# Fused transformer stack on eight cores: bias rows on one partition, residual sums in PSUM, scores in four row groups, idle products moved

## Chip, cores and metric

The kernel runs on all 8 cores of one Trainium2 chip. Every core runs the same program on its own batch element, so nothing is exchanged. The metric is the device time in microseconds of the slowest core.

## What is computed

Per core, x is 128 tokens x 128 features, and it passes through three conditioned transformer layers (self-attention, cross-attention, MLP, with 16 heads of 8 features) and a last layer of prototypes and three experts. Cut to what matters:

```python
h = layernorm(x) * (1 + scale(cond)) + shift(cond)
q, k, v = h @ Wq + bq, ctx_or_h @ Wk + bk, ctx_or_h @ Wv + bv
o = softmax(q @ k.T / sqrt(8), masked) @ v        # layer 1: 64-token windows, and top-16 of 77 keys
x = x + gate(cond) * (o @ Wo + bo)                # the residual of an attention
x = x + gate(cond) * (act(h @ W1 + b1) @ W2 + b2) # the residual of an MLP
# last layer: router softmax over 3 experts, a gate vector, output = x + sigmoid(gate) * mixture
```

## The kernel before

The order of the work is written out by hand: the program of each engine loops over eleven phases, SELF, CROSS, GELU, WINDOW, TOP, GLU, ROPE, CROSS, GELUT, PROTO, EXPERTS (numbers 0 to 10), and semaphores tie the engines together. All data stays in SBUF; one tile of 128x128 is the whole state.

One attention phase runs so. VectorE (DVE) takes the statistics of X (`statistics`, L1145), GpSimd (POOL) raises the variance to the power -0.5 (L474), DVE writes XN (L1154), TensorE (PE) transposes it (`transpose_xn`, L859), DVE applies scale and shift and writes HT (L1172; a plain copy in phase 1). PE projects keys, queries and values (`project`, L871 to L889). DVE copies the keys four times, each with the mask of one head position (KM, L1220 and L1219). ScalarE (ACT) copies the queries in four chunks of 32 rows into QZ, whose other rows are zero (`copy_q`, L585), and PE multiplies all 128 rows of a chunk with KM into one PSUM bank per chunk of four heads (`scores`, L938; L935 in WINDOW). In ROPE, POOL writes the four chunks (`rope_sums`, L537). DVE takes maxima (L1292), ACT the exponentials (L624 by head, L628 for a chunk that DVE has shifted, L1298). PE transposes the weights (L956, L963), ACT and DVE copy them, PE multiplies with the values (L987), and DVE normalises (ON). PE transposes ON (L997), ACT copies it (L660), PE applies the output weight into bank BY (`project_out`, L1003), and DVE adds it to X, or to XP = X plus bias row, which POOL made before (`with_bias`, L511; `residual`, L1390). An MLP phase has fc1 (L1009, L1011), an activation on ACT (L668) and fc2 (L1017) into BY.

The setup of later layers is put between phases: `setup_cols` (L756), `setup_kv` (L763 to L767), `setup_qk` (L838, products of 32 rows in four row groups), and `setup_rows` (L850, L853), which makes the gates as rows. In phase 0 `setup_rows` comes after the transposes of two score chunks and waits for the rest of layer 0's weights (`loaded["w0"]`); in phases 3 and 6 it comes between the transpose of XN and the projections. DVE reads it in `read_rows` (L1233, L1212) and adds there the bias rows of ROWS_BC, which one DMA spreads over all 128 partitions (`loaded["rows"]`, which also counts the router's bias; the wait is for both). `convert_masks` (L1261 to L1267) stands in DVE's order before the keys of phase 0, and waits for all three masks. Every time the table of ACT's functions changes, `preload` does it ahead (L572).

`idle` issues products of zeros (L738), of 128x512 in bf16, in numbers set by the table IDLE. The DMA queue of the inputs is SyncE's (SP), in the order of L443 to L457; X comes by ACT's.

## Time and profile before

| | us |
|---|---|
| runs of the kernel | 132.77, 132.99, 133.38 (median 132.99) |
| the profiled execution, span of its slowest core (core 1) | 132.1 |
| its other cores | 125.1 to 130.8 |
| busy in core 1: PE, DVE, ACT, POOL | 111.6, 78.9, 61.7, 24.2 |

The profile tells the profiled execution's own time as the span from the first to the last instruction of each core, and it is that of the slowest. It was one execution; the median of the other runs lies 0.9 us above its span. A busy PE holds its idle products too (24.4 us in core 1). Times below are from the start of a core's span.

### The profile page before, as it was taken

To read this page: it belongs to the slowest core of one execution; us is meant where nothing else is said; L and a number is where in the kernel's file an instruction comes from. 1 tells how busy PE (TensorE), PEld (TensorE's weight loads), DVE (VectorE), ACT (ScalarE), POOL (GpSimd) and SP (SyncE) were. 2 spreads that over 40 slices of the span, in tenths; PEclk is the share of its full clock that TensorE was granted. 3 is DMA by queue.
4 is the path that set the end of the run, shared out by engine and by line. 5 is a ranking of instruction groups with operands and counts; after the bars stand their busy time and mean duration, and the time that the engine had idled before them with its cause. 6 is when DMAs were issued, how large, how long until landed. Compare 5 with 4: busy or idle time off the path is not lost.

```text
span 132.1 us, 2189 instructions; the slowest of 8 cores (125.1 to 132.1 us)
## 1 busy us (share of the span) xinstructions
PE 111.6 (85%) x738; PEld 69.0 (52%) x738; DVE 78.9 (60%) x322; ACT 61.7 (47%) x184; POOL 24.2 (18%) x46
## 2 busy tenths in 40 slices
PE   7799709999988997899966989967998998897991
PEld 2366405656654473565213556653465654585970
DVE  6568334245836378546999546747874684464362
ACT  4569500045862849303609451820970095471740
POOL 5100017110002209020082004018500100201000
PEclk9999975556999999999999999999999999999998
DMA  4698399999000000000000000000000000000000
GB/s 90 127 250 293 90 344 304 350 348 385 37 0 0 5 0 0 0 0 5 0 2 0 0 0 0 5 0 0 0 0 0 7 0 2 2 0 0 5 0 20
DMA packets 2032, 8.83 MB, mean 67 GB/s; under 512 B 612, under 2 KB 1380, under 8 KB 1380
## 3 DMA queue, kind: packets, MB, share of 16 engines
q1 hardware_dynamic: 1876, 8.62, 20.6%
q8 instruction: 6, 0.10, 0.3%
q10 hardware_dynamic: 144, 0.07, 0.2%
q14 instruction: 6, 0.05, 0.1%
HBM read 8.61 MB, written 0.07 MB: 66 GB/s over the span
## 4 chain that ended last, share of the span: by engine, by line
PE 27%; issue 20%; DVE 10%; ACT 6%; POOL 5%; POOLq 1%; DVEq 0%; ACTq 0%
PE PS L1025 2%; PE PS L738 2%; DVE left_a L1311 2%; PE PS L1017 2%; PE PS L1009 2%; PE PS L1058 1%; DVE top8a L1305 1%; ACT E L638 1%; ACT E L624 1%; ACT PT L645 1%; PE PS L859 1%; DVE left_b L1324 1%; POOL rstd L474 1%; POOL QZ L537 1%; ACT QZ L585 1%
## 5 line engine op out<-in xcount | busy, mean ns | idle before, releaser
L738 PE MATMUL PS<-zero_b 128*128 128x512 bf16 x70 | 24.4, 435 | 2.4 <-POOL zero_b L464 0.9
L624 ACT ACTIVATE E<-PS,MX 128x128 f32<-128x128 f32 (+2 forms) x48 | 12.0, 366 | 10.4 <-DVE MX L1292 10.3
L474 POOL TENSOR_TENSOR rstd<-var_eps,minus_half 128x1 f32<-128x1 f32 x10 | 5.5, 551 | 60.7 <-DVE var_eps L1149 60.7
L1292 DVE TENSOR_REDUCE MX<-PS 128x4 f32<-128x512 f32 (+2 forms) x20 | 11.0, 551 | 6.5 <-PE PS L938 6.1
L738 PEld LDWEIGHTS PS<-zero_b 128*128 128x128 bf16 x70 | 7.7, 126 | 10.7 <-issue 3.7
L585 ACT ACTIVATE QZ<-PS,FIRST 32x128 f32<-32x128 f32 x15 | 5.4, 359 | 15.1 <-PE PS L869 10.7
L956 PE MATMUL PS<-FIRST,E 128*77 128x128 f32 (+1 forms) x66 | 10.3, 282 | 2.3 <-ACT E L624 1.5
L956 PEld LDWEIGHTS PS<-FIRST,E 128*77 128x77 f32 (+1 forms) x66 | 7.4, 144 | 7.0 <-ACT E L624 4.1
L572 ACT ACT_TABLE_LOAD x8 | 10.3, 1283 | 0.1
L993 PE MATMUL PS<-FIRST,OT 128*128 128x128 f32 x24 | 5.1, 319 | 3.9 <-DVE OT L1348 3.9
L938 PE MATMUL PS<-KM,QZ 128*128 128x512 f32 (+1 forms) x18 | 7.4, 555 | 1.2 <-DVE KM L1219 0.9
L1154 DVE TENSOR_SCALAR XN<-X,mean_var,rstd 128x128 f32<-128x128 f32 x10 | 3.8, 383 | 6.7 <-POOL rstd L474 6.7
L1390 DVE TENSOR_TENSOR X<-XP,PS 128x128 f32<-128x128 f32 x7 | 2.0, 287 | 9.3 <-PE PS L1003 6.2
L660 ACT ACTIVATE ONT<-PS 128x128 f32<-128x128 f32 (+2 forms) x7 | 1.7, 262 | 12.0 <-PE PS L997 12.0
L645 ACT ACTIVATE PT<-PS 77x512 f32<-77x512 f32 (+2 forms) x10 | 5.9, 594 | 1.6 <-PE PS L956 1.6
L993 PEld LDWEIGHTS PS<-FIRST,OT 128*128 128x128 f32 x24 | 2.9, 149 | 5.8 <-DVE OT L1348 4.1
L938 PE MATMUL PS<-KMC,QZ 128*128 128x308 f32 x14 | 5.8, 572 | 0.0
L859 PE MATMUL PS<-FIRST,XN 128*128 128x128 f32 x10 | 3.3, 332 | 2.6 <-DVE XN L1154 2.5
L938 PEld LDWEIGHTS PS<-KM,QZ 128*128 128x128 f32 x18 | 3.3, 189 | 4.3 <-issue 2.2
L1344 DVE COPY PT<-PS 128x512 f32<-128x512 f32 (+2 forms) x8 | 4.9, 618 | 1.0 <-PE PS L956 0.9
L638 ACT ACTIVATE E<-PS,MX 128x77 f32<-128x77 f32 x16 | 3.9, 326 | 2.8 <-DVE left_a L1311 2.7
L1172 DVE TENSOR_SCALAR HT<-PS,PRM 128x128 f32<-128x128 f32 (+2 forms) x9 | 3.5, 394 | 2.9 <-PE PS L859 2.9
(231 smaller groups left out, 234.4 us busy)
## 6 DMA issues: line engine op xcount, KB each, us to landing
W<-in_w SPq DMA_DIRECT2D x1, 2052.5 KB, 27.6
W<-in_w SPq DMA_DIRECT2D x1, 1920.0 KB, 18.8
W<-in_w SPq DMA_DIRECT2D x1, 1600.0 KB, 21.9
W<-in_w SPq DMA_DIRECT2D x1, 1088.0 KB, 8.3
ROWS_BC<-in_rows SPq DMA_DIRECT2D x1, 1088.0 KB, 12.2
W<-in_w SPq DMA_DIRECT2D x1, 192.0 KB, 4.2
W<-in_w SPq DMA_DIRECT2D x1, 128.0 KB, 3.3
TABLES<-in_tables SPq DMA_DIRECT2D x1, 128.0 KB, 18.3
```

Of the source, the lines that this page charges most:

```text
L474: pool.tensor_tensor(rstd[:, :], var_eps[:, :], minus_half[:, :], ALU.pow).then_inc(rstd_done.sem, 1)
L572: act.activation(table_probe[:, 3 + p:4 + p], table_probe[:, 0:1], func)
L585: ins = act.activation(QZ[lo:hi, c, :], PS[lo:hi, BQ, 0:P], ACT.Identity, bias=vcol(l, "q" if kind in CTX else "qkv", 0, 1, lo, hi))
L624: ins = act.activation(dst[:, j, :], bank(c, j * n, j * n + n), ACT.Exp, bias=MX[:, c, j:j + 1])
L638: ins = act.activation(E1[:, c, j, :], bank(c, j * NC, j * NC + NC), ACT.Exp, bias=MX[:, c, j:j + 1])
L645: act.activation(dst, src, ACT.Copy).then_inc(pt_ready[c].sem, 1)
L738: pe.matmul(bank(at, 0, 512), zero_b[:, :].broadcast_to([P, P]), zero_b[:, :].broadcast_to([P, 512]), start=True, stop=True)
L938: ins = pe.matmul(bank(c, h0 * n, h1 * n), QZ[:, c, :], keys_of(p)[:, h0:h1, 0:n], start=kind not in (CROSS, ROPE), stop=True)
L956: ins = pe.transpose(bank(BT[c], j * P, j * P + P, n), E[:, c, j, 0:n], ident)
L993: pe.transpose(bank(c, P, 2 * P), OT[:, c, :], ident).then_inc(ot_done.sem, 1)
L1292: dve.tensor_reduce(MX[:, c, :], bank(c, 0, CH * n).rearrange("p (h k) -> p h k", h=CH), AX.X, ALU.max, negate=True).then_inc(max_done.sem, 1)
L1344: dve.tensor_copy(dst, src).then_inc(pt_ready[c].sem, 1)
```

## The change

- The bias rows are one row of 2179 numbers on one partition (ROWS1), with the router's bias at its end. The DMA that spread 1088 KB over 128 partitions and the one for the router are gone.
- The masks of the keys are spread over 128 partitions instead, so that four row groups can each read one.
- The sum x + bias + product is made in PSUM: `carry_x` multiplies X by the identity into BY, `add_bias` a row of ones with the bias row, and the output weight or fc2 adds to it. `residual`, `with_bias` and XP are gone; `statistics` reads BY, and ACT copies BY to X (`save_x`), for which `normalise` waits.
- The gates' biases are added the same way in `setup_rows`, by a product of the ones with one row; so are the router's and the output gate's in the last layer, whose DVE additions go.
- The queries are one tile QT, copied once. The scores use 32 rows of QT and KM each, so the four chunks lie in four row groups; in SELF and WINDOW the first half of the heads goes through all chunks before the second half.
- Idle products: 9 instead of 8 at the start, one before and three (instead of one) after the first transpose, fewer around phases 1, 2 and 4, and 3 or 5 behind the scores of the softmax phases, which wait for what DVE reads from their bank. The one in the output projection gives its place to the bias where there is one.
- ACT's table loads for an MLP and for what follows it come after `save_x`.

The inputs' DMAs on SP; before:

```order
L445 DMA W0<-in_w0 128x384
L446 DMA key_mask_u<-in_key_mask0 1x77
L447 DMA key_mask_u<-in_key_mask2 1x77
L448 DMA self_mask_u<-in_self_mask 128x128
L449 DMA W0<-in_w0 128x2176
L450 DMA ROWS_BC<-in_rows 128x2176
L452 DMA CT<-in_ctx 128x77
```

and now, where the row and two spread masks stand ahead of the third mask and of W:

```order
L448 DMA W0<-in_w0 128x384
L449 DMA ROWS1<-in_rows 1x2179
L450 DMA key_mask_u<-in_key_mask0 128x77
L451 DMA key_mask_u<-in_key_mask2 128x77
L452 DMA self_mask_u<-in_self_mask 128x128
L453 DMA W0<-in_w0 128x2176
```

PE in phase 3 (WINDOW), from the transpose of XN to the first scores; before:

```order
L859 MATMUL PS<-FIRST,XN 128x128 [waits xn_ready]
L850 MATMUL PS<-W1,silu_cond 128x384
L853 MATMUL PS<-W1,FIRST 128x128
L871 MATMUL PS<-HT,W1 128x128 [waits h_ready]
L876 MATMUL PS<-HT,W1 128x128
L885 MATMUL PS<-W1,HT 64x64 x4
L738 MATMUL PS<-zero_b 128x512 [waits qk_ready]
L935 MATMUL PS<-KM,QZ 64x128 [waits km_ready,qz_ready]
L935 MATMUL PS<-KM,QZ 64x128
L935 MATMUL PS<-KM,QZ 64x128 [waits km_ready]
```

and now:

```order
L840 MATMUL PS<-FIRST,XN 128x128 [waits xn_ready]
L830 MATMUL PS<-W1,silu_cond 128x384
L832 MATMUL PS<-ROWS1,ones_f 128x384
L835 MATMUL PS<-W1,FIRST 1x128
L852 MATMUL PS<-HT,W1 128x128 [waits h_ready]
L857 MATMUL PS<-HT,W1 128x128
L866 MATMUL PS<-W1,HT 64x64 x4
L906 MATMUL PS<-KM,QT 64x128 [waits km_ready,q_ready,qk_ready]
L906 MATMUL PS<-KM,QT 64x128 x7
L906 MATMUL PS<-KM,QT 64x128 [waits km_ready]
L906 MATMUL PS<-KM,QT 64x128 x7
```

One product, L832, stands between L830 and the projections; the idle product ahead of the scores is gone, and each chunk is in 4 products of its own row group, half by half.

DVE from the last part of ON in phase 0 to the normalisation of phase 1; before (from the residual on):

```order
L1390 TENSOR_TENSOR X<-XP,PS 128x128 [waits y_done,xp_ready]
L1145 BN_STATS stats<-X 128x6 [waits x_updated]
L1147 BN_AGGR mean_var<-stats 128x2 [waits stats_done]
L1149 TENSOR_SCALAR var_eps<-mean_var 128x1 [waits aggr_done]
L1154 TENSOR_SCALAR XN<-X,mean_var,rstd 128x128 [waits rstd_done]
```

and now:

```order
L1393 TENSOR_TENSOR ON<-PS,rsum 128x32 [waits ot_done,last_rsum_ready]
L1169 BN_STATS stats<-PS 128x6 [waits y_done]
L1171 BN_AGGR mean_var<-stats 128x2 [waits stats_done]
L1173 TENSOR_SCALAR var_eps<-mean_var 128x1 [waits aggr_done]
L1180 TENSOR_SCALAR XN<-X,mean_var,rstd 128x128 [waits rstd_done,x_saved]
```

The statistics wait for the product itself, and XN waits for the copy on ACT besides.

The core of the diff:

```diff
-IDLE = {"start": 8, "norm": {1: 4, 2: 4, 3: 4, 4: 5, 5: 2, 6: 1, 7: 1, 8: 1}, "modulate": 1,
-        "keys": {WINDOW: 1}, "search": 2}
+IDLE = {"start": 9, "cols": 1, "norm": {1: 3, 2: 1, 3: 4, 4: 4, 5: 2, 6: 1, 7: 1, 8: 1}, "modulate": {0: 3},
+        "maxima": {SELF: 5, CROSS: 3, WINDOW: 5, TOP: 0, ROPE: 5}, "search": 2}
+OPENED_EARLY = (2,)
...
-            sp.dma_start(key_mask_u[:, 0, :], key_mask0).then_inc(loaded["masks"], 16)
-            sp.dma_start(key_mask_u[:, 1, :], key_mask2).then_inc(loaded["masks"], 16)
+            sp.dma_start(ROWS1[:, :], rows).then_inc(loaded["rows"], 16)
+            sp.dma_start(key_mask_u[:, 0, :], key_mask0.partition_broadcast(P)).then_inc(loaded["masks"], 16)
+            sp.dma_start(key_mask_u[:, 1, :], key_mask2.partition_broadcast(P)).then_inc(loaded["masks"], 16)
...
-            sp.dma_start(ROWS_BC[:, :, :].rearrange("p r d -> p (r d)"), rows.partition_broadcast(P)).then_inc(
-                loaded["rows"], 16)
-            sp.dma_start(router_b[:, :], router_row.partition_broadcast(P)).then_inc(loaded["rows"], 16)
...
+            def save_x(p):
+                act.wait_ge(stats_done.sem, stats_done.count(p))
+                act.activation(X[:, :], bank(BY, 0, P), ACT.Copy).then_inc(x_saved.sem, 1)
...
-                for c in range(qk_chunks(p), NCH):
-                    lo, hi = 32 * c, 32 * c + 32
-                        ins = act.activation(QZ[lo:hi, c, :], PS[lo:hi, BQ, 0:P], ACT.Identity,
+                act.activation(QT[:, :], bank(BQ, 0, P), ACT.Identity,
...
-                ins = pe.matmul(bank(BSET, 0, n), condition(l).broadcast_to([P, P]), w(l, "gates", 0, n), start=True,
-                                stop=True)
+                pe.matmul(bank(BSET, 0, n), condition(l).broadcast_to([P, P]), w(l, "gates", 0, n), start=True,
+                          stop=False)
+                ins = pe.matmul(bank(BSET, 0, n), ones_f[:, :], row(ROW[l, "g_ff" if l == 0 else "gates"], NGATES[l]),
+                                start=False, stop=True)
...
+            def scores_of_heads(p, c, h0, h1):
+                return pe.matmul(bank(c, h0 * n, h1 * n), QT[lo:lo + 32, :], keys_of(p)[lo:lo + 32, h0:h1, 0:n],
+                                 start=kind not in (CROSS, ROPE), stop=True)
...
+            def carry_x(p):
+                    pe.wait_ge(x_saved.sem, x_saved.count(p))
+                pe.matmul(bank(BY, 0, P), ident, X[:, :], start=True, stop=False)
+            def add_bias(p):
+                wait_setup(pe, bias_folded, p)
+                pe.matmul(bank(BY, 0, P), ones_f[:, :], row(out_bias(p)), start=False, stop=False)
...
             def project_out(p):
+                carry_x(p)
                 pe.wait_ge(on_ready.sem, on_ready.count(p, 2))
                 pe.transpose(bank(BON, 0, P), ON[:, :], ident).then_inc(onT_done.sem, 1)
-                idle(1, BX)
+                if out_bias(p) is None:
+                    idle(1, BX)
+                else:
+                    add_bias(p)
...
             def mlp(p):
+                if p not in OPENED_EARLY:
+                    carry_x(p)
+                    add_bias(p)
...
+                    dve.wait_ge(y_done.sem, y_done.count(p - 1))
+                    dve.bn_stats(stats[:, :], bank(BY, 0, P)).then_inc(stats_done.sem, 1)
...
+                pe.matmul(bank(BX, 0, P), ones_f[:, :], row(ROW[3, "gate2"]), start=True, stop=False)
                 pe.wait_ge(hidden_ready, 1)
-                pe.matmul(bank(BX, 0, P), HE[:, 0, :], w(3, "gate2"), start=True, stop=True).then_inc(gate2_done, 1)
+                pe.matmul(bank(BX, 0, P), HE[:, 0, :], w(3, "gate2"), start=False, stop=True).then_inc(gate2_done, 1)
```

## Rows read from the trace of the kernel before

**Rows 1.** Spans of cores 0 and 1, mean granted TensorE clock (1.000 is 2.4 GHz).
```profile
core 0: 125.1 us, clock 1.000
core 1: 132.1 us, clock 0.944
```

**Rows 2.** Timeline of core 1: start us, us, engine, line, operation [idle before].
```profile
18.70 0.42 DVE L1233 TENSOR_TENSOR GATES<-PS,ROWS_BC 128x256 f32<-128x256 f32 x1 [4.29 <-DMA router_b<-in_router_row]
```

**Rows 3.** The same place in the timeline of core 0.
```profile
15.73 0.41 DVE L1233 TENSOR_TENSOR GATES<-PS,ROWS_BC 128x256 f32<-128x256 f32 x1
```

**Rows 4.** Busy time by window, core 1; the granted clock is third from the end.
```profile
20.00:25.00 5.00, 4.89 (x20) 3.18 (x19) 2.12 (x10) 0.28 (x1) 2.75 (x5) 0.50 0.94 308
```

**Rows 5.** DMA issues of core 1: size, us from issue to landing.
```profile
W<-in_w SPq DMA_DIRECT2D x1, 1088.0 KB, 8.3
...
CT<-in_ctx SPq DMA_DIRECT2D x1, 38.5 KB, 12.0
...
router_b<-in_router_row SPq DMA_DIRECT2D x1, 1.5 KB, 13.9
```

**Rows 6.** Timeline of core 1, three DMA issues of SyncE.
```profile
3.30 0.43 SPq L449 DMA_DIRECT2D W<-in_w  x1
...
4.24 0.43 SPq L452 DMA_DIRECT2D CT<-in_ctx  x1
...
4.71 1.35 SPq L453 DMA_DIRECT2D router_b<-in_router_row  x1
```

**Rows 7.** Timeline of core 1, phase 0: keys, scores, first maxima, Exps, gate rows.
```profile
6.98 0.88 DVE L1220 SCALAR_TENSOR_TENSOR KM<-PS,FIRST 128x256 f32<-128x256 f32 x2
...
7.61 3.71 PE L938 MATMUL PS<-KM,QZ 128*128 128x256 f32 x10 [0.23 <-ACT QZ L585]
...
8.78 0.69 DVE L1292 TENSOR_REDUCE MX<-PS 128x4 f32<-128x512 f32 x1 [0.93 <-PE PS L938]
...
9.51 3.21 ACT L624 ACTIVATE E<-PS,MX 128x128 f32<-128x128 f32 x12 [0.49 <-DVE MX L1292]
...
12.23 0.60 PE L850 MATMUL PS<-W,silu_cond 128*128 128x256 f32 x2
```

**Rows 8.** The first maxima of phase 0 in the timeline of core 0.
```profile
10.19 0.69 DVE L1292 TENSOR_REDUCE MX<-PS 128x4 f32<-128x512 f32 x1 [1.90 <-PE PS L938]
```

**Rows 9.** Timeline of core 0, the boundary of phases 0 and 1.
```profile
19.32 0.29 DVE L1390 TENSOR_TENSOR X<-XP,PS 128x128 f32<-128x128 f32 x1 [1.41 <-PE PS L1003]
...
19.64 0.29 DVE L1145 BATCH_NORM_STATS2 stats<-X 128x6 f32<-128x128 f32 x1
...
21.41 0.33 PE L859 MATMUL PS<-FIRST,XN 128*128 128x128 f32 x1 [0.33 <-DVE XN L1154]
```

**Rows 10.** The page's group of the transposes of XN: busy, mean ns | idle before, releaser.
```profile
L859 PE MATMUL PS<-FIRST,XN 128*128 128x128 f32 x10 | 3.3, 332 | 2.6 <-DVE XN L1154 2.5
```

**Rows 11.** Chain that ended last, core 1: start us, us, what.
```profile
58.46 1.11 PE PS L738 x5
...
87.19 0.65 PE PS L850 x2
...
125.97 0.41 PE PS L1055 x2
```

**Rows 12.** Timeline of core 0, phase 6: projection, queries of POOL, head masks.
```profile
80.78 0.49 PE L871 MATMUL PS<-HT,W 128*128 128x128 f32 x2
...
82.48 2.16 POOL L537 TENSOR_TENSOR QZ<-rope_q 32x128 f32<-32x128 f32 x4 [2.98 <-DVE rope_q L1282]
82.64 1.17 DVE L1219 TENSOR_TENSOR KM<-k_roped,FIRST 128x256 f32<-128x256 f32 x2
```

**Rows 13.** Timeline of core 0, phase 3: first maxima, first Exps.
```profile
42.31 1.29 DVE L1292 TENSOR_REDUCE MX<-PS 128x4 f32<-128x256 f32 x3
...
43.12 1.74 ACT L624 ACTIVATE E<-PS,MX 128x64 f32<-128x64 f32 x8
```

**Rows 14.** Timeline of core 0: four 32-row products in four row groups.
```profile
77.68 0.80 PE L838 MATMUL PS<-KMC,W 32*128 32x308 f32 x8
```

More of the change, by code:

```diff
@@ L920, in scores @@
+            def scores(p):
+                kind, first = PHASES[p], qk_chunks(p)
+                if first:
                     pe.wait_ge(h_ready.sem, h_ready.count(p))
                     pe.wait_ge(qk_ready, qk_products(p))
-                    pe.matmul(bank(c, 0, CH * n), HT[:, :], QKC[:, c, :, :], start=False,
-                              stop=True).then_inc(s_done.sem, 1)
-                    return
-                pe.wait_ge(qz_ready.sem, qz_ready.count(p, c + 1))
-                if c == 0 and kind in CTX:
+                    for c in range(first):
+                        scores_of_keys(p, c)
+                    if first == NCH:
+                        return
+                pe.wait_ge(q_ready.sem, q_ready.count(p))
+                if kind in CTX:
@@ L940, in scores @@
-                ins.then_inc(s_done.sem, 1)
+                    for c in range(first, NCH):
+                        ins = scores_of_heads(p, c, h0, h1)
+                        if h1 == CH:
+                            ins.then_inc(s_done.sem, 1)
             def transposes(p, c):
@@ L1081, in _ @@
                         add_masks(p)
-                    idle(IDLE["keys"].get(kind, 0))
-                    for c in range(NCH):
-                        scores(p, c)
+                    scores(p)
+                    if IDLE["maxima"][kind]:
+                        for event in (cols_read, kv_read, vc_read, co_read):
+                            wait_setup(pe, event, p)
+                        wait_setup(pe, rows_read, p if p else -1)
+                        if p == PWEIGHTS_AT:
+                            pe.wait_ge(pweights_read, 1)
+                        idle(IDLE["maxima"][kind], BSET)
                     if kind == TOP:
@@ L1210, in add_bias_row @@
             def add_bias_row(l, name):
-                row = ROWS_BC[:, ROW[l, name], :]
-                return dve.tensor_tensor(row, bank(BSET, 384, 512), row, ALU.add)
+                bias = row(ROW[l, name])
+                return dve.tensor_tensor(bias, bank(BSET, 384, 512, 1), bias, ALU.add)
             def mask_heads(dst, keys, bias, n, h0=0, h1=CH):
```

193 lines of the change are left out of this document (81 added, 112 removed).

## The prediction

> **What bounds the kernel now.** I read the spans of the cores first, since the metric is the slowest of eight. Core 1 takes 132.1 us at a mean clock of 0.944, core 0 takes 125.1 us at 1.000 [rows 1]: one program, 7.0 us apart. The timeline shows where they part. In core 1 DVE stands 4.29 us before it reads the gate rows, released by the landing of the router's bias [rows 2]; in core 0 the same read starts at 15.73 without a wait [rows 3]. PE has nothing to do meanwhile, and after it core 1 runs at a granted clock of 0.50, that is 1.2 GHz, at 20 to 25 us [rows 4]. From that read to the end core 1 needs 132.1 - 18.70 = 113.4 us and core 0 125.1 - 15.73 = 109.4 us [rows 1 to 3]: 4.0 us are the price of the lower clock, beside the wait of 4.3.
>
> The chain of waits is broken there, and in the rest it walks through all engines: no engine is full, and a stage's time is the length of its chain. A term counts only where it lengthens that chain. A difference of 0.5% (0.66 us) is about what a measurement of this kernel can tell from no change.
>
> **1. The spread rows go: -8.3 us.** DVE's wait was for two transfers that now are one row, issued ahead of everything that is large. The wait of 4.3 us goes, and the clock's 4.0 us with it if PE then has work; the sum is 132.1 - 8.3 = 123.8. The bounds: the wait alone (-4.3) and both.
>
> **2. The masks and W come later: +1.0 us.** SP now issues the row and two spread masks ahead of the third mask and of W. An issue takes 0.43 us, and 1.35 us for the router's spread bias [rows 6]; I take 0.7 us later for W, which landed at 3.30 + 8.3 = 11.6 us, while PE took up its gate rows at 12.23 [rows 5 to 7]. So 0.6 us of delay are free, and then PE waits, in phase 0, with `setup_rows` ahead of the transposes of chunk 2. DVE's keys at 6.98 [rows 7] stand behind the conversion of the masks, so a late mask delays all of phase 0. The nearest row for 128 small packets is the router's bias in core 1: it landed at 4.71 + 13.9 = 18.6, against 4.24 + 12.0 = 16.2 for the context ahead of it, so 2.4 us [rows 5, 6]. That is the upper bound, twice: 4.8 us. In core 0 the same step was not waited for [rows 3], so the lower bound is 0. I take 1.0, near the lower end, because that row was taken in the stretch in which a broadcast of 1088 KB was still being read on all cores, and here nothing of the kind is ahead. By the Trainium skill, "DMA: Bandwidth & Descriptors", section "Why small descriptors are slow", a packet costs some three cycles of a bus beside its bytes; 16 packets a queue would then cost far under 0.1 us, and the sum would go by the issues alone. No run here shows it.
>
> **3. The residual leaves DVE: -2.1 us.** From the residual to the statistics are 19.64 - 19.32 = 0.32 us [rows 9], at nine boundaries 2.9 us: the statistics now wait for the product itself. ACT's copy to X runs beside the rest of the statistics and POOL's power (the transpose comes 1.8 us after the statistics start [rows 9], a copy takes 0.3 us), so XN's new wait costs nothing. But PE must be free for the transpose. It waited 2.5 us in all for XN at its ten transposes [rows 10], and not evenly: 0.33 us in rows 9, almost nothing at phases 3 and 4, where setup and idle products reach up to it. The bounds are 1.2 and 2.9; I take 2.1.
>
> **4. The gates' rows on PE: +1.7 us.** In phases 3 and 6 a product of one row (384 columns, fp32) goes in ahead of the projections. The full product of that width takes 0.65 us, which is 0.22 for 128 columns, and a one-row product of 128 columns takes 0.41 [rows 11], so I add 0.19: 0.84 each. PE is at its work there without a gap, for the first projection shows no wait [rows 12]; so both count. That PE has slack there would make it 0, the lower bound. In phase 0 the same product lies inside the delay of step 2.
>
> **5. Carry and bias: +0.3 and +0.4 us.** In the output projection the carry stands before ON is ready, and the bias in the idle product's place, during ACT's copy: nothing. In phases 5 and 8 both (0.22 + 0.41 us) stand behind an idle product in the window in which DVE writes HT; I take 0.15 each over the window (0 to 0.6). In phase 2 they stand ahead of the transpose, where three idle products went. In the last phase, where the chain runs through PE's products alone [rows 11], the row of the output gate adds 0.41.
>
> **6. One query tile and four row groups: -0.6 us.** Four products of 32 rows and 308 columns take 0.80 us together [rows 14]; phase 0's scores take 3.71 us for four chunks at full rows [rows 7]. So PE ends earlier by some 2.5 us. But the first maxima wait only for the first chunk, and then ACT's 12 exponentials follow on each other, 3.21 us from 9.51 on [rows 7]. They set the end in phases 0 and 6; DVE's maxima do in the CROSS phases. What is left: in phase 3 ACT starts its exponentials at 43.12, when the first maxima have been done since 42.31 + 0.43 = 42.74 [rows 13]; with one copy of the queries instead of four it starts 0.34 us earlier. In phase 6 POOL's four sums (2.16 us) ran beside DVE's head masks, 1.17 us instead of 0.88 in phase 0 [rows 7, 12]: -0.25. By the Trainium skill, "TensorEngine Tiling (Array Packing)", section "Theoretical Speedup", a contraction of 32 rows or fewer goes up to four times as fast; had the scores set the time, both phases would give back that 2.5 us, and the sum would be 5 us lower. The same page's section "PSUM Bottleneck" warns of what rows 7 show.
>
> **7. Idle products behind the scores: 0.** Five take 1.1 us at full clock [rows 11], less than PE gives back in step 6, and the first transposes wait for the Exps. At half clock they take 2.2 us, and still end about when the second chunk's Exps do.
>
> **Sum.** 132.1 - 8.3 + 1.0 - 2.1 + 1.7 + 0.7 - 0.6 = 124.5 us for a core that keeps its clock. The slowest of eight will not be that core: core 0, too, lost 10.19 - 8.78 = 1.4 us to slow products before its first maxima [rows 7, 8]. The nine products at the start and the three at the first transpose stand against just this loss; I keep half of it, 0.7. That gives 125.2 us of span, and with the 0.9 us by which the median of the runs stands above the profile's span, **126.1 us**.
>
> **Rivals.**
> - *The clock falls once more in phase 0.* PE waits for W or a mask after its scores are done early, and the slowest core pays between 1.4 [rows 7, 8] and 4.0 us (step 1). For it: PE has 2.5 us less work there. Against: five idle products follow. Middle value 2.7: 128.8 us.
> - *Setup and rows do not cost.* The one-row products of steps 4 and 5 fall into slack: -2.4, so 123.7 us. For it: PE waited 2.5 us at the transposes [rows 10]. Against: rows 11, 12.
> - *The row groups do not run at once.* Then in phase 0 the second half of chunk 0 comes behind three more half products of 0.43 us (+1.3 us), in phase 3 behind half as much (+0.6): 128.0 us. Against: rows 14.
> - *Slower: the spread masks choke the queue.* If each costs 2.8 us or more before the third mask lands, the keys of phase 0 start 5.6 + 0.7 us late, less 0.5 of slack; PE then stands idle over 5 us, the clock falls as in core 1, and the old wait is back under another name: 126.1 - 1.0 - 0.7 + 5.8 + 4.0 = 134.2 us. It is slower than before by over 0.5% from 2.6 us a mask on. For it: 2.4 us in rows 5 and 6. Against: core 0 had no such wait [rows 3].
>
> - *The scores set the time.* If phases 0 and 6 each gave back PE's 2.5 us, it would be 121.1 us. Against: the Exps of rows 7, which nothing shortens. This is what the skill's speedup of up to four times would bring.
>
> **Chances.** Forecast 0.54; clock falls again 0.21; rows cost nothing 0.13; row groups in turn 0.05; spread masks choke 0.05; scores set the time 0.02. The range of 123.2 to 129.3 leaves out the last two, and the far ends of the second and third. Faster by over 0.5% is 0.95 (all but the masks' case), the same 0.02 (its part with 2.2 to 2.6 us a mask), slower 0.03.
>
> **What the profile would show.** Step 1: no wait of DVE on a DMA at the gates, a landing of the row under 5 us, spans of all cores within 2 us and clocks over 0.98. Step 2: an idle time of up to 1 us before the mask conversion or before the gate product. Step 3: the statistics start under 0.1 us after the product's end. Step 4: the first projection of phases 3 and 6 starts 0.8 us after HT is done. Step 6: scores of phase 0 in under 1.5 us, the Exps as dense as before. A wait of DVE of several us on a mask, or a clock of 0.5 for more than 3 us in the slowest core, would make the forecast wrong.

## The result, and the profile after

The changed kernel takes 136.65 us (median of five runs, 135.51 to 137.01) against 132.99 for the kernel before beside it (131.17 to 136.67): ratio 1.036, 95% interval 1.025 to 1.048. It is slower, where 126.1 us was forecast, and the range (123.2 to 129.3) missed. The profiled execution took 135.51 us, its longest core 133.7. Executions come in a faster and a slower state, and this one counts as slow, as do six of the twelve profiled below; in the fast ones alone the main finding is the same (in phases 9 and 10, 18 of 24 cores lose the clock in kernels with three one-row products late in the program, and 0 of 24 in kernels without them).

The first view is again the list of cores, to be read against [rows 1].

```profile
core: us from the first to the last instruction, mean granted TensorE clock
core 0: 131.1 us, clock 0.958
core 1: 132.1 us, clock 0.933
core 2: 129.6 us, clock 0.967
core 3: 129.4 us, clock 0.966
core 4: 133.6 us, clock 0.921
core 5: 133.7 us, clock 0.929
core 6: 130.1 us, clock 0.945
core 7: 130.9 us, clock 0.974
```

No core is at full clock throughout now; before, core 0 was [rows 1]. Below, a *fall* is a stretch in which the granted clock drops from 1.00 to 0.50 (2.4 to 1.2 GHz) while the core is at work. What the change was made for did happen: core 5 reads its gates with no wait on a transfer (timeline of core 5, DVE), where core 1 stood 4.29 us [rows 2].

```profile
17.36 0.41 DVE L1257 COPY GATES<-PS 128x256 f32<-128x256 f32 x1
```

**A new wait ahead of the keys.** Timeline of core 7, DVE, then PE:

```profile
10.51 0.20 DVE L1283 TENSOR_SCALAR key_mask_b<-key_mask_u 128x77 bf16<-128x77 uint8 x1 [4.24 <-DMA self_mask_u<-in_self_mask]
...
11.00 0.87 DVE L1246 SCALAR_TENSOR_TENSOR KM<-PS,FIRST 128x256 f32<-128x256 f32 x2
...
6.87 0.39 PE L870 MATMUL PS<-W,HT 128*128 128x128 f32 x2
11.63 1.93 PE L909 MATMUL PS<-KM,QT 32*128 32x256 f32 x16 [4.37 <-DVE KM L1246]
13.48 1.03 PE L717 MATMUL PS<-zero_b 128*128 128x512 bf16 x2
```

The third mask, issued behind the two spread ones, holds DVE 4.24 us; the keys start at 11.00 instead of 6.98 [rows 7], PE stands idle 4.37 us, and its idle products then take about 0.5 us each: the clock fell at 11.85 us. The wait is 1.16 to 4.24 us in the eight cores, over 3 us in cores 1, 4 and 7, and these three are the ones that lose the clock there.

**Later falls.** Core 5 keeps its clock in phase 0 and loses it three times later. Windows of core 5 (columns: busy time and count of each engine, PEclk, DMA share, GB/s):

```profile
53.20:60.00 6.80, 6.80 (x20) 2.60 (x17) 2.40 (x13) 0.57 (x2) 0.00 (x0) 0.50 0.00 0
88.00:93.00 5.00, 3.29 (x20) 1.48 (x21) 4.11 (x8) 2.53 (x11) 2.48 (x4) 1.00 0.00 0
94.10:97.50 3.40, 3.40 (x39) 1.96 (x37) 1.87 (x5) 1.63 (x5) 0.00 (x0) 0.50 0.02 5
120.00:124.50 4.50, 4.46 (x39) 4.24 (x37) 1.83 (x10) 3.22 (x10) 0.00 (x0) 1.00 0.00 0
125.00:131.50 6.50, 5.82 (x19) 4.27 (x18) 1.83 (x8) 0.47 (x2) 0.00 (x0) 0.50 0.00 0
```

Ahead of the fall at 94.1 PE is busy 3.29 of 5 us, in phase 6, where the short scores leave gaps. Ahead of the one at 124.85 it is busy 4.46 of 4.50 us; so there it is not the profile's busy share that fell. Products of PE in phases 9 and 10 in core 0, which has its full clock there, and then in core 5:

```profile
118.26 0.38 PE L808 MATMUL PS<-ROWS,ones_f 1*128 1x3 f32 x2
118.57 0.49 PE L1038 MATMUL PS<-FIRST,W 128*128 128x128 f32 x2
118.90 0.27 PE L840 MATMUL PS<-FIRST,XN 128*128 128x128 f32 x1
119.67 0.45 PE L1043 MATMUL PS<-QK,HT 128*128 128x77 f32 x2 [0.50 <-DVE HT L1198]
...
124.19 0.48 PE L1065 MATMUL PS<-ROWS,ones_f 1*128 1x128 f32 x2
124.61 0.49 PE L1067 MATMUL PS<-W,HE 128*128 128x128 f32 x2
125.02 0.48 PE L1069 MATMUL PS<-BEO,ones_f 1*128 1x128 f32 x2
125.44 0.71 PE L1072 MATMUL PS<-E2O,HE 128*128 128x128 f32 x4
```

```profile
125.13 0.79 PE L1069 MATMUL PS<-BEO,ones_f 1*128 1x128 f32 x2
125.85 1.22 PE L1072 MATMUL PS<-E2O,HE 128*128 128x128 f32 x4
```

Three experts' rounds of 1.05 us each become 1.88. To place all this I take the length of each phase as the time from DVE's statistics of one to those of the next (the last reaches to DVE's last operation). "Full clock" is what cores without a fall in that phase show; in phase 0, where the waits differ from core to core, that is a range.

| phases | before, full clock | after, full clock | after, core 5 |
|---|---|---|---|
| 0 | 15.98 (core 0) to 17.26; all cores: to 19.65 | 16.50 to 17.23; all cores: to 20.32 | 17.07 |
| 1, 2, 3 | 12.60, 5.24, 12.77 | 12.18, 5.22, 13.24 | 12.19, 5.21, 13.24 |
| 4, 5 | 21.38, 6.55 | 21.10, 6.59 | 24.00, 6.59 |
| 6 | 16.36 | 16.70 | 17.94 |
| 7, 8 | 11.75, 5.35 | 11.48 to 11.58, 5.19 | 11.49, 5.20 |
| 9 and 10 | 11.50 in all cores | 12.44 (cores 0, 7) | 15.00 |

Six of eight cores take 14.4 to 15.0 us for phases 9 and 10, five lose the clock in phase 4 or 5 (before: core 2 alone), two in phase 6.

### The profile page after: what moved, and what is told of

It reads as the page before. It is cut to its first block, busy times and chain, and to the rows that moved or that the text cites. A ratio compares the mean times of both kernels' runs of the same rounds, so it can differ in the third digit from the quotient of the medians.

```text
span 133.7 us, 2298 instructions; the slowest of 8 cores (129.4 to 133.7 us)
## 1 busy us (share of the span) xinstructions
PE 115.3 (86%) x807; PEld 71.0 (53%) x807; DVE 75.0 (56%) x311; ACT 60.3 (45%) x182; POOL 19.2 (14%) x35
## 4 chain that ended last, share of the span: by engine, by line
PE 62%; DVE 16%; ACT 10%; DMA 4%; issue 3%; SPq 2%; POOL 0%; DVEq 0%; ACTq 0%
ACT E L600 7%; PE PS L717 5%; PE PS L978 4%; PE PS L947 4%; DMA self_mask_u<-in_self_mask 4%; PE PS L1038 4%; PE PS L909 3%; PE PS L1072 3%; PE PS L1030 3%; PE PS L899 2%; PE PS L1022 2%; PE PS L735 2%; PE PS L999 2%; PE PS L1013 2%; PE PS L954 2%
## 5 line engine op out<-in xcount | busy, mean ns | idle before, releaser
L717 PE MATMUL PS<-zero_b 128*128 128x512 bf16 x79 | 25.4, 426 | 3.1 <-POOL zero_b L465 0.9
L600 ACT ACTIVATE E<-PS,MX 128x128 f32<-128x128 f32 (+2 forms) x48 | 11.8, 369 | 12.5 <-DVE MX L1314 12.5
L717 PEld LDWEIGHTS PS<-zero_b 128*128 128x128 bf16 x79 | 7.5, 115 | 15.6 <-issue 5.7
L1314 DVE TENSOR_REDUCE MX<-PS 128x4 f32<-128x512 f32 (+2 forms) x20 | 10.1, 543 | 2.7 <-PE PS L909 2.4
L1169 DVE BATCH_NORM_STATS2 stats<-PS 128x6 f32<-128x128 f32 x9 | 2.7, 299 | 11.3 <-PE PS L1013 8.1
L556 ACT ACTIVATE X<-PS 128x128 f32<-128x128 f32 x9 | 2.5, 278 | 9.0 <-DVE stats L1169 9.0
L562 ACT ACTIVATE QT<-PS,FIRST 128x128 f32<-128x128 f32 x4 | 1.5, 367 | 11.1 <-PE PS L850 7.5
L626 ACT ACTIVATE PT<-PS 77x256 f32<-77x256 f32 (+2 forms) x12 | 3.8, 361 | 3.4 <-PE PS L954 3.0
L978 PE MATMUL PS<-PT,VC 77*32 77x128 f32 x96 | 4.7, 282 | 0.6 <-ACT PT L621 0.6
L909 PE MATMUL PS<-KM,QT 32*128 32x256 f32 (+1 forms) x24 | 2.3, 477 | 3.0 <-DVE KM L1246 2.3
L1370 DVE COPY OT<-PS 128x128 f32<-128x128 f32 x12 | 3.5, 289 | 1.7 <-PE PS L978 1.3
```

What stands on the lines that cost most here:

```text
L600: ins = act.activation(dst[:, j, :], bank(c, j * n, j * n + n), ACT.Exp, bias=MX[:, c, j:j + 1])
L717: pe.matmul(bank(at, 0, 512), zero_b[:, :].broadcast_to([P, P]), zero_b[:, :].broadcast_to([P, 512]), start=True, stop=True)
L909: return pe.matmul(bank(c, h0 * n, h1 * n), QT[lo:lo + 32, :], keys_of(p)[lo:lo + 32, h0:h1, 0:n], start=kind not in (CROSS, ROPE), stop=True)
L978: ins = pe.matmul(PS[32 * j:32 * j + 32, c, 0:P], vals[0:n, CH * c + j, :], PT[0:n, c, j, :], start=True, stop=True, skip_group_check=True)
L1314: dve.tensor_reduce(MX[:, c, :], bank(c, 0, CH * n).rearrange("p (h k) -> p h k", h=CH), AX.X, ALU.max, negate=True).then_inc(max_done.sem, 1)
```

## The experiments

Two theories stood after this. **Thin products:** a product that uses one row of the array counts for the clock as if PE stood still, and the spread masks are the wait of phase 0. **Gaps:** it is the idle time between products. Numbers of cores, here and in the table at the end of this section, are of one profiled execution each. Ratios are to the kernel before, run in the same batch, with their 95% interval; where there is none, the median of the kernel before in that batch is given.

### Phase 0: conversion behind the maxima

```diff
-                if p == 0:
-                    convert_masks()
                 if kind in (SELF, WINDOW):
                     own_keys(p)
...
                             subtract(p, c)
+                if p == 0:
+                    convert_masks()
```

> The changed kernel with one edit: DVE converts the three masks behind its maxima of phase 0, not ahead of the keys. Theory (the masks' landing delays phase 0 and lets the clock fall there): the keys of phase 0 start at about 7.0 us in every core instead of 9.2 to 11.2, no core has a granted clock under 1 between 10 and 17 us, and the statistics of phase 1 start at 19.6 to 20.5 in all cores; the later falls stay as they are, so the time is 136.65 less the spread of phase 0: 133 to 135 us. Rival (W, not the masks, is late in phase 0): the keys start early, but PE then waits for W at the gates' rows and phase 1 starts no earlier than now, 136 to 137 us.

134.21 us (132.54 to 137.02; the kernel before: 133.24). The keys start early, and four cores need 15.3 to 15.6 us for phase 0. But the other four lose the clock, at 14.3 to 15.5 us. Timeline of core 3, PE:

```profile
11.52 0.66 PE L947 MATMUL PS<-FIRST,E 128*128 128x128 f32 x4 [0.38 <-ACT E L600]
14.20 0.67 PE L830 MATMUL PS<-W,silu_cond 128*128 128x256 f32 x2 [2.02 <-issue]
```

In that core W, issued behind the three masks, landed 10.2 us after its issue. So both theories were partly right: the masks hold the keys, and behind them W is late.

### Phase 0: masks on four partitions

```diff
-            sp.dma_start(key_mask_u[:, 0, :], key_mask0.partition_broadcast(P)).then_inc(loaded["masks"], 16)
+            sp.dma_start(key_mask_u[0:P:32, 0, :], key_mask0.partition_broadcast(NCH)).then_inc(loaded["masks"], 16)
...
+                for lo in range(0, P, 32):
+                    ins = dve.tensor_scalar(key_mask_b[lo:lo + 1, 0, :], key_mask_u[lo:lo + 1, 0, :], REPLACED, 10.0,
```

> The changed kernel with the two key masks written to the four partitions that the products read, not to 128: eight small packets instead of 256; order of issue and place of the conversion unchanged, the conversion is eight one-row operations instead of two (about 0.6 us more on DVE). Theory (the spread masks hold up the third mask, as the prediction's slower rival has it): DVE's wait for the self mask, 2.2 us in core 5 and 3.0 to 4.2 in cores 1, 4 and 7 of the changed kernel, is under 1 us in all cores, and phase 0 is 1 to 2 us shorter. Rival (the third mask is late because it is issued behind 416 KB that eight cores read at once): the wait stays at 2 to 4 us less the 0.6 us of the conversion that now lies behind it, and phase 0 takes 0.5 us longer; time 136 to 138.

134.00 us (132.33 to 135.38, ten runs), ratio 1.003 (0.996 to 1.011). The slowest start of the conversion among eight cores is now 7.13 us, where it was 10.51; the longest wait is 1.10 us (core 0; this is core 4):

```profile
6.89 0.82 DVE L1284 TENSOR_SCALAR key_mask_b<-key_mask_u 1x77 bf16<-1x77 uint8 x4 [1.09 <-DMA self_mask_u<-in_self_mask]
```

Same issues in the same order, 8 packets for 256: it is the spreading that holds up the third mask, by 3.4 us from slowest core to slowest core. Phase 0 takes 16.7 to 17.6 us, with the longer conversion in it. The bound "under 1 us" was missed by 0.1. The wait isn't all there is to the falls of phase 0: cores 0, 4 and 5 still lose the clock at 10.6 us, for 3.4 us each, behind waits of 1.10, 1.09 and 0.32 us and 1.9 to 2.6 us in which PE stood idle ahead of the scores.

### Phase 0: masks behind W

```diff
-            sp.dma_start(key_mask_u[:, 0, :], key_mask0.partition_broadcast(P)).then_inc(loaded["masks"], 16)
-            sp.dma_start(key_mask_u[:, 1, :], key_mask2.partition_broadcast(P)).then_inc(loaded["masks"], 16)
-            sp.dma_start(self_mask_u[:, :], self_mask).then_inc(loaded["masks"], 16)
             sp.dma_start(W[0][:, W0_FIRST:], w_dram[0][:, W0_FIRST:]).then_inc(loaded["w0"], 16)
             sp.dma_start(CT[:, :], ctx_t).then_inc(loaded["context"], 16)
+            sp.dma_start(key_mask_u[:, 0, :], key_mask0.partition_broadcast(P)).then_inc(loaded["masks"], 16)
+            sp.dma_start(key_mask_u[:, 1, :], key_mask2.partition_broadcast(P)).then_inc(loaded["masks"], 16)
+            sp.dma_start(self_mask_u[:, :], self_mask).then_inc(loaded["masks"], 16)
...
                     norm_last(p)
+                    if p == 0:
+                        convert_masks()
```

> The changed kernel with the three masks' transfers issued behind W and the context, and their conversion behind the last normalisation of phase 0. With the conversion alone moved, the undisturbed cores had the statistics of phase 1 15.3 to 15.6 us after those of phase 0 instead of 16.5, and four cores lost clock at 14.3 to 15.5 us behind a wait of 2.0 us for W. Theory (W is the last thing that phase 0 waits for, and its three issues of delay cost a core its clock): W lands 1.2 us earlier, PE's wait for it is under 1 us in all cores, no clock falls ahead of 20 us, phase 0 takes 15.0 to 15.6 us in all, and the time is 131.5 to 134 us with the later falls as they are. Rival (the landing of W is set by all eight cores' reading, not by its issue): it lands when it did, up to three or four cores fall at 14 to 16 us, and the time is 134 us as before.

130.83 us (130.00 to 132.49, ten runs), ratio to before 0.991 (0.984 to 0.998). No clock falls ahead of 20 us; phase 0 takes 15.1 to 15.7 us in seven cores and 16.5 in one. That is 5.8 us less than the changed kernel, and 0.7 better than the best I expected; against the kernel before it is less than 2%. In the profiles the longest phase 0 shrinks from 20.3 to 16.5 us, 3.8 us; the rest of the 5.8 isn't placed. The later falls are nearly as they were: phases 9 and 10 take over 12.5 us in five cores.

### The end: three late rows over the whole array

```diff
+        ONES = sb("ONES", [P, P])
+        LATE = sb("LATE", [P, 2 * P + NE])
...
+            pool.memset(LATE[:, :], 0.0).then_inc(consts_ready, 1)
...
-                pe.matmul(bank(BX, 0, P), ones_f[:, :], row(ROW[3, "gate2"]), start=True, stop=False)
+                pe.matmul(bank(BX, 0, P), ONES[:, :], LATE[:, P:2 * P], start=True, stop=False)
```

> The changed kernel with three of its one-row products (the bias of phase 8, the router's bias, the output gate's bias) made over 128 rows of the array: ones against a tile whose first row holds the bias and whose other rows are zero. Same columns, same place, same result. Theory (a one-row product counts for the clock as if PE stood still): the fall at 120.7 to 126.2 us, which six of eight cores have, comes only behind the end; phases 9 and 10 take 12.4 us in all cores instead of 14.4 to 15.0, and the time falls by about 2 us, to 134 to 135 (other falls stay). Rival (it is the idle time of PE ahead of HT in phase 9, 0.3 and 0.5 us, that counts): the falls stay in at least four cores and the time is 136 to 137.5 us.

133.73 us (132.76 to 134.68), ratio 1.017 (1.003 to 1.031). Phases 9 and 10 take 11.80 us in all eight cores, where 12.4 was expected. Timeline of core 1, PE:

```profile
126.21 0.39 PE L1073 MATMUL PS<-LATE,ONES 128*128 128x128 f32 x2
126.43 0.39 PE L1075 MATMUL PS<-W,HE 128*128 128x128 f32 x2
126.75 0.48 PE L1077 MATMUL PS<-BEO,ones_f 1*128 1x128 f32 x2
```

There are two gains here. The row over 128 lines of the array takes 0.22 us to the next product, the one-row product L1065 above took 0.42. And the clock is kept. Phases 4 and 5 were not helped: six cores fall there.

### The end: more work in the gap

```diff
                     elif p != PROTO_AT:
                         idle(IDLE["modulate"].get(p, 1), idle_bank)
+                    else:
+                        for j in range(4):
+                            pe.matmul(hidden_block(j), zero_b[:, :].broadcast_to([P, P]),
+                                      zero_b[:, :].broadcast_to([P, P]), start=False, stop=False)
```

> The changed kernel with four products of zeros, 128 columns each (some 0.4 us together), in phase 9 between the transpose and the modulated HT, where PE stands idle 0.5 us. Theory (the clock falls because PE's work ahead of 120 us has just too much idle time in it): the falls at 120.7 to 126.2 us are gone or seen in two cores at most, phases 9 and 10 take 12.4 to 12.6 us, and the time falls by about 2 us to 134 to 135. Rival (thin one-row products, not idle time): the falls stay in at least four cores; time 136 to 137.5 us.

134.95 us (134.84 to 137.21), ratio 1.023 (1.015 to 1.032). Five of eight cores still lose the clock before the end. Timeline of core 0, PE:

```profile
118.71 0.39 PE L1099 MATMUL PS<-zero_b 128*128 128x128 bf16 x4
119.38 0.45 PE L1043 MATMUL PS<-QK,HT 128*128 128x77 f32 x2 [0.28 <-DVE HT L1202]
```

The gap is down from 0.50 to 0.28 us, not closed, and the fall stays. By the falls this is the rival's outcome, and it speaks for the thin products; the time, though, is in the theory's range of 134 to 135. Alone this run would not decide.

### The end: three thin products in the kernel before

```diff
+                if p == 8:
+                    pe.matmul(bank(0, 0, P), ones_f[:, :], ones_f[:, :], start=True, stop=True)
...
+                    pe.matmul(bank(BQ, 400, 403), ones_f[:, :], ones_f[:, 0:NE], start=False, stop=False)
...
+                pe.matmul(bank(BX, 0, P), ones_f[:, :], ones_f[:, :], start=True, stop=True)
```

> The kernel before the change with three one-row products added at the places where the change has them (phase 8 ahead of HT, the setup of phase 9, ahead of the output gate), into banks that nothing reads; the result is untouched. Theory (one-row products make the clock fall at the end): phases 9 and 10 take 11.5 us plus 0.3 to 0.8 for the products in cores that keep the clock, and at least three of eight cores lose it between 117 and 127 us and take 13.5 to 14.5; the time rises by 1.5 to 3 us. Rival (it takes the changed kernel's shifted waits too, for X and HT): phases 9 and 10 take 11.8 to 12.3 in all cores, no fall ahead of the end, and the time rises by 0.3 to 0.8 us.

134.45 us (133.62 to 137.83; the kernel before: 133.59); the 0.9 us over before is less than was expected and within the spread. The profile is clear: phases 9 and 10 take 12.1 us in four cores and 14.0 to 14.3 in four (before: 11.50 in eight). Timeline of core 1, PE:

```profile
120.80 0.48 PE L1055 MATMUL PS<-ones_f 1*128 1x128 f32 x2
121.22 0.49 PE L1057 MATMUL PS<-W,HE 128*128 128x128 f32 x2
121.63 0.57 PE L1059 MATMUL PS<-BEO,ones_f 1*128 1x128 f32 x2
122.13 1.22 PE L1062 MATMUL PS<-E2O,HE 128*128 128x128 f32 x4
```

### The control: full products that take about as long

```diff
-                pe.matmul(bank(BX, 0, P), ones_f[:, :], ones_f[:, :], start=True, stop=True)
+                for _ in range(2):
+                    pe.matmul(bank(BX, 0, P), ident, ident, start=True, stop=True)
```

> A control for the three one-row products in the kernel before, where four of eight cores lost the clock at 120 to 123 us: at the same three places two products each over 128 rows (identity by identity, 128 columns), which take as long as a one-row product or longer; nothing reads them. Theory (it is the empty array of a one-row product that the clock answers to, not the time it takes): phases 9 and 10 take 11.8 to 12.3 us in all eight cores, no fall between 117 us and the end, and the time is within 1 us of the kernel before. Rival (the time that is added stretches the gaps, whatever the product): at least three cores fall and take 13.5 to 14.5 us there, as with the one-row products.

132.82 us (131.52 to 134.38, ten runs), ratio 1.003 (0.997 to 1.010). Phases 9 and 10 take 11.95 us in all eight cores, without a fall. Timeline of core 1, PE: 

```profile
119.68 0.61 PE L1058 MATMUL PS<-FIRST 128*128 128x128 f32 x4
120.13 0.39 PE L1060 MATMUL PS<-W,HE 128*128 128x128 f32 x2
```

The pair takes 0.45 us to the next product, the thin one 0.42: same time, same place, and the clock answers to the one and not to the other. The spans of the other executions agree with the profiles: the mean clock over all cores and executions is 0.961 with the thin products (4 executions) and 0.979 with the pairs (10), beside 0.973 and 0.976 for the kernel before in their batches.

### All rows over the whole array

```diff
-        ROWS1 = sb("ROWS1", [1, NROW * P + NE])
+        ROWS1 = sb("ROWS1", [P, NROW * P + NE])
...
+            pool.memset(ROWS1[:, :], 0.0).then_inc(rows_zero, 1)
...
+            act.wait_ge(rows_zero, 1)
+            act.dma_start(ROWS1[0:1, :], rows).then_inc(loaded["rows"], 16)
```

> The changed kernel with every bias and gate row (not the experts' output rows) as a product over 128 rows of the array: the row lies on partition 0 of a tile that GpSimd zeroes first, and ScalarE issues its transfer at about 4 us. The three late ones alone brought phases 9 and 10 from 12.4 to 15.0 down to 11.80 us in every core. Theory (one-row products count for the clock as if PE stood still, everywhere): phases 9 and 10 stay at 11.8, the falls at 52 to 60 us and at 65 to 75 us, which 4 of 8 cores of the changed kernel and 6 of 8 of the last variant had, are seen in at most two cores, phases 3 and 6 are 0.2 to 0.3 us shorter each, and the time is 129 to 132 us. Rival (the falls of phase 4 have another cause: its search, or the short scores ahead of it): at least four cores fall there, and the time is 132.5 to 134.5 us.

130.66 us (129.56 to 132.16), ratio 0.988 (0.978 to 0.999). One core falls in phase 4, none in phase 6, none in 9 and 10. At full clock phases 2, 3, 5, 6 and 8 are 0.29, 0.20, 0.28, 0.40 and 0.28 us shorter. The masks still cost phase 0 (15.4 to 20.2 us).

### Row groups undone

```diff
-                return pe.matmul(bank(c, h0 * n, h1 * n), QT[lo:lo + 32, :], keys_of(p)[lo:lo + 32, h0:h1, 0:n],
+                return pe.matmul(bank(c, h0 * n, h1 * n), QZ[:, c, :], keys_of(p)[:, h0:h1, 0:n],
```

> The changed kernel with its row groups undone: four query tiles with zero rows, full-row score products chunk after chunk, as before the change; the idle products behind the scores stay. Theory (in phase 6 the short scores leave PE idle ahead of the transposes and the clock falls there, and elsewhere): the falls at 93 to 97 us in cores 5 and 7 are gone, and phase 6 takes 16.9 to 17.2 us in all cores instead of 16.7 to 18.0; the falls in phase 4 and in the last phases, where the scores are of keys or far behind, stay. Time 135 to 137. Rival (thin products all through the kernel hold the clock down): the falls at 65 to 75 and at 120 to 132 us go too, no core under 0.97, and the time is 129 to 131 us. Second rival (row groups have no part in it): all falls stay, and with 2.5 us more PE work in phase 0 it is 136 to 138.

137.79 us (137.44 to 140.30), ratio 1.044 (1.037 to 1.052). That is more than the 135 to 137 of the theory, and in the range of the second rival. Phase 6 takes 17.23 us in all eight cores with no fall, phase 3 13.7; phase 0 takes at least 18.15 us and six cores lose the clock in it. The edit also brings back the four copies of the queries (in phase 6 four sums of POOL) and a zeroed tile, and the five idle products now stand behind longer scores. So row groups and single query tile together are worth 0.5 us each in phases 3 and 6 and up to 1.6 in phase 0. Phase 6 keeps its clock without them, where 2 of 8 cores lost it; that alone is weak, and the runs on phase 6 below say more. The falls at the end and in phase 4 stay.

### Both mends together

This is the full tile for all rows, the experts' three output rows too, and the masks behind W.

```diff
-        BEO = sb("BEO", [1, NE, P])
+        BEO = sb("BEO", [P, NE, P])
```

> All rows over 128 rows of the array (the experts' three output rows too), and the masks behind W with the late conversion. Theory (late masks and one-row products are what made the change slower): the two gains add, 136.65 less 1.5 to 3 for phase 0 and less 3 to 5 for the rows: 129 to 131.5 us, below the 133 us of the kernel before; phases 9 and 10 take 11.2 to 11.6 us. Rival (the clock falls as often, only elsewhere, as a kernel with more work in less time always finds a gap): 132.5 to 134 us, no better than before.

**126.58 us** (124.09 to 128.38, seven runs), ratio 0.946 (0.936 to 0.955): faster than both kernels, and 2.4 us below the best that was expected. Phase 0 takes 14.7 to 15.0 us in all eight cores, phases 9 and 10 take 10.65. The three experts' rounds take 0.67 us each instead of 1.05, so a one-row product costs 0.38 us more than a full one when its slower neighbours are counted. Timeline of core 4, PE, one round:

```profile
116.68 0.39 PE L1075 MATMUL PS<-BEO,ones_f 128*128 128x128 f32 x2
116.91 0.61 PE L1078 MATMUL PS<-E2O,HE 128*128 128x128 f32 x4
117.35 0.39 PE L1075 MATMUL PS<-BEO,ones_f 128*128 128x128 f32 x2
```

From the list of cores:

```profile
core 2: 124.8 us, clock 0.956
core 3: 122.9 us, clock 0.986
core 4: 121.7 us, clock 1.000
core 5: 121.8 us, clock 1.000
core 6: 123.2 us, clock 0.982
```

### Idle products in phase 6

```diff
                         transposes(p, 0)
+                        if kind == ROPE:
+                            idle(1, BSET)
                         transposes(p, 1)
...
+                        if kind == ROPE:
+                            idle(1, BSET)
                         transposes(p, 2)
```

> The combined kernel (all rows over 128 rows of the array, masks behind W, late conversion) with two more idle products in phase 6, one ahead of the transposes of chunk 1 and one ahead of those of chunk 2, where PE waits 0.37 us each for ScalarE's exponentials. In that kernel six of eight cores lost the clock at 88 us and took 17.6 us for phase 6 instead of 16.3; with the row groups undone no core of eight did. Theory (the short scores leave gaps there, and the clock answers to them): no fall or at most two at 88 us, phase 6 takes 16.3 to 16.5 us, and the time is 125 to 126.3 us against 126.6. Rival (two products of 0.2 us are not enough, it takes the work of the full-row scores): at least four cores fall, and the time is 126.3 to 127.

127.12 us (125.41 to 127.48): no gain in time, where 125 to 126.3 was expected. All eight cores take 16.3 us for phase 6, where six took 17.6, so there the clock answers to the gaps that the short scores leave. But two cores lost it in phase 4 and those two were the slowest (125.5, 124.7 us; the others 121.6 to 123.1). With seven runs the two versions can't be told apart.

### Without the idle products behind the scores

```diff
-        "maxima": {SELF: 5, CROSS: 3, WINDOW: 5, TOP: 0, ROPE: 5}, "search": 2}
+        "maxima": {SELF: 0, CROSS: 0, WINDOW: 0, TOP: 0, ROPE: 0}, "search": 2}
```

> The combined kernel without the idle products behind the scores (five, three, five, none and five by kind of phase). Theory (they do no work on the path and hold the clock; the prediction costed them at nothing): phases keep their lengths to 0.1 us where the clock is held, but more cores fall in phases 0 to 4 and 6, mean clock 0.94 to 0.97 instead of 0.99, and the time is 129 to 133 us. Rival (they hold nothing, as full-row bias products and early weights were what mattered): falls as in the combined kernel, time 126 to 127 us.

134.45 us (132.99 to 136.62), ratio 1.011 (1.002 to 1.020), 7.9 us more than with them and more than the 129 to 133 expected. Every core loses the clock three or four times before its end; mean clock over all cores and runs 0.917 instead of 0.991. Where the clock is held, the phases are no shorter: phase 0 takes 14.94 us in core 0, phase 1 12.18. Timeline of core 4, PE, in phase 0:

```profile
7.72 1.15 PE L915 MATMUL PS<-KM,QT 32*128 32x256 f32 x16 [0.23 <-ACT QT L568]
10.81 0.68 PE L953 MATMUL PS<-FIRST,E 128*128 128x128 f32 x4 [1.94 <-ACT E L606]
11.85 1.11 PE L953 MATMUL PS<-FIRST,E 128*128 128x128 f32 x4 [0.35 <-ACT E L606]
```

### The falls, counted

Cores of eight whose phase is longer than at full clock by 0.4 us or more, in the profiled execution:

| kernel | phases 4, 5 | phase 6 | phases 9, 10 |
|---|---|---|---|
| before | 1 | 0 | 0 |
| before + three thin / + three full pairs | 1 / 1 | 0 / 0 | 4 / 0 |
| changed | 5 | 2 | 6 |
| masks behind maxima / on four partitions / behind W | 2 / 4 / 3 | 4 / 2 / 1 | 3 / 6 / 5 |
| row groups undone | 4 | 0 | 7 |
| work in the gap of phase 9 | 5 | 3 | 5 |
| three late rows full | 6 | 1 | 0 |
| all rows full | 1 | 0 | 0 |
| both mends / + idle in phase 6 | 1 / 2 | 6 / 0 | 0 / 0 |
| both mends, no idle behind scores | 4 | 8 | 0 |

In the last column the kernels with the three late rows thin stand at 36 of 56, those with them full or without them at 0 of 56.

## Why the prediction was wrong, by its own steps

Against core 0 before (125.1 us of span), the forecast of 125.2 for the slowest core was +0.4 for phase 0, -0.5 for phases 1 to 8, +0.2 for the end, and nothing for a clock lost later. Core 5 measured +1.2 (its statistics of phase 1 start at 20.88 us), -0.3, +0.9, and **6.7 us of lost clock** (24.00 - 21.10, 17.94 - 16.70 and 15.00 - 12.44): 133.6, and its span is 133.7. The prediction expected spans within 2 us of each other and clocks over 0.98; they are 129.4 to 133.7 us and 0.921 to 0.974.

- **The sum failed where it said "for a core that keeps its clock".** It had one term for clock, 0.7 us, ahead of the first maxima. That the change alters what PE does ahead of each place where it has little work, in every phase, was in no step. The signs that the prediction named for being wrong, a wait of several us on a mask and a clock of 0.5 for more than 3 us in the slowest core, both came. The rival of one more fall had the mechanism, but in phase 0 alone and for a gap alone.
- **Step 1 (spread rows, -8.3).** The wait went. But 4.3 and 4.0 us were more than the 7.0 between the two cores: the read of the gates came 18.70 - 15.73 = 2.97 us later, as part of the wait of 4.29 was slack. The step was 1.3 us too large, and the clock's part holds only if nothing else takes the clock.
- **Step 2 (masks and W, +1.0 of 0 to 4.8).** The largest term that was mis-sized. The waits were 1.16 to 4.24 us, and taking the masks behind W gives 5.8 us of time, 3.8 of them seen in the longest phase 0. The bounds were right and the choice, near the lower end, was wrong: the reason given, that no broadcast of 1088 KB lies ahead, left out that two spread masks are themselves 256 small packets. The slower rival had this mechanism and its chance was 0.05. It wasn't what made the slowest core of the profile, as core 5 reached phase 1 at 20.9 us; in the medians it counts. By the Trainium skill, "DMA: Bandwidth & Descriptors", section "Why small descriptors are slow", each packet has some three cycles of overhead; by the estimate made from that figure the packets should have cost far under 0.1 us beside their bytes. The runs on four and on 128 partitions differ by 3.4 us from slowest core to slowest core, and the measurement decides.
- **Step 3 (residual, -2.1).** Right in kind; its size was not measured alone. Phases 1, 4 and 7, which have no new gates' row, are 0.43, 0.27 and 0.27 us shorter (with fewer idle products in 1 and 4). Timeline of core 0 after, PE and DVE:

```profile
19.85 0.46 PE L1013 MATMUL PS<-WG0so,ONT 128*128 128x128 f32 x2
20.34 0.30 DVE L1169 BATCH_NORM_STATS2 stats<-PS 128x6 f32<-128x128 f32 x1 [1.34 <-PE PS L1013]
```

  The statistics start 0.03 us behind the product's end at 20.31. At the last boundary PE was not free: with the router's row ahead of it the transpose starts 0.38 us behind XN (118.90 against 118.17 + 0.35), where it was 0.06 before, and comes 2.16 us behind the start of the statistics instead of 1.77.
- **Step 4 (gates' rows, 0.84 each).** The size was right: in core 2 L832 starts at 41.12 and the next product at 41.96. What it missed is that with all rows over the whole array phases 3 and 6 are 0.2 and 0.4 us shorter, and that a thin row costs clock.

```profile
41.12 0.91 PE L832 MATMUL PS<-ROWS,ones_f 1*128 1x384 f32 x2
41.96 0.38 PE L835 MATMUL PS<-W,FIRST 128*1 128x128 f32 x2
```

- **Step 5.** The output gate's row costs the 0.41 us forecast (124.19 to 124.61). The router's row (118.26 to 118.57, 0.31 us) was forgotten; it makes most of the 0.39 us by which the transpose comes later (step 3). These two are 0.8 of the 0.94 us by which phases 9 and 10 grew at full clock (12.44 for 11.50); the rest is small shifts.
- **Step 6 (row groups, -0.6).** They run at once: 16 products in 1.15 us (the timeline without the idle products, above). Undone together with the single query tile, phases 3 and 6 grow by 0.45 and 0.53 us, more than the 0.34 and 0.25 forecast, and phase 0 by up to 1.6, where the sum had nothing. The Exps of phase 0 are as dense as forecast: 12 in 3.20 us in core 0, 3.21 in [rows 7].
- **Step 7 (idle products behind the scores, 0).** The cost was right and the question wrong: they cost nothing on the path and were taken as worth nothing, and without them the combined kernel is 7.9 us slower, far more than the row groups give.

The combined kernel is at 126.58 us, near the 126.1 of the forecast. That is chance: it has edits and gains that the sum did not know.

## What to carry to other kernels

Where the slowest of eight cores sets the time, count what each edit does to the clock as its own term: for each stretch in which PE is thinly used, ask what the edit takes out of it, and put the term into the sum even if the trace before shows no fall there. Here a row added by a one-row product took twice the time of one over a zeroed tile of 128 rows, and put the clock at risk. A mask that is spread over the partitions did best behind the weights that are needed first, with its conversion behind the work that does not need it.

## What the runs showed of the hardware

- The granted clock fell to 0.50 (1.2 GHz) behind a stretch in which PE was busy 4.46 of 4.50 us. Three one-row products added in phases 8 to 10 bring such a fall about in 4 of 8 cores of a kernel that had it in none; three pairs over 128 rows that take about as long, in 0 of 8. The Trainium skill, "TensorE: Matmul & The Clock Gate", section "What's actually happening", has the gate go by how busy PE has been recently; the runs fit that only if a one-row product weighs less there than its busy time in the profile. What exactly the chip counts stays open: no run varied the rows between 1 and 128.
- A one-row fp32 product of 128 columns takes 0.42 us to the next, one over 128 rows 0.22. The products behind it are slower too (the four of L1072, 0.64 us to the next round; the same four of L1078 behind a full row, 0.44), so that it costs 0.38 us more in all.
- Two transfers of 9.6 KB each, spread over 128 partitions, held up the 16 KB behind them: its reader started at 7.82 to 10.51 us, and at 6.27 to 7.13 with the masks on four partitions.
- Idle products of zeros hold the clock: 126.58 us with those behind the scores, 134.45 without, at a mean clock of 0.991 and 0.917.
- Left open: the falls at 50 to 76 us, in a search of DVE where PE has little to do, are seen in 1 of 8 cores before, in 5 after the change and in 1 or 2 with all rows full (and the idle products behind the scores in place), so they are rarer but not gone; whether more idle products in the search would end them wasn't tried.
